# One pair of states of a selective scan gets its inputs from VectorE instead of TensorE

### Which function is being tuned?

```python
xn = layernorm(x) * (1 + scale) + shift
x_in, z = split(xn @ in_proj_w.T)
u = silu(causal_depthwise_conv(x_in, 4 taps))
dt_r, B, C = split(u @ x_proj_w.T, [64, 16, 16])
dt = softplus(dt_r @ dt_proj_w.T + dt_proj_b)
A = -exp(A_log)
for t in range(512):                      # for each inner channel and state
    h = h * exp(dt[t] * A) + (dt[t] * u[t]) * B[t]
    y[t] = sum over the states of h * C[t]
out = x + gate * (((y + u * D_param) * silu(z)) @ out_proj_w.T)
```

### What does the change do?

In the first three batches the pair of states 8 and 9 (set 4, `WIDE`) of each chunk gets its scan inputs from DVE: two multiplies of dt*u with rows of B that a load has broadcast to all partitions of SBUF (`b_rep`). PE, the diagonal tiles and their loads skip that set, and PSUM buffers are counted over the sets that remain. For each of these batches the two rows of B are stored to DRAM and loaded back behind the rows of C. The products dt*u of POOL and their transposes come chunk by chunk, 16 units apart, instead of soon after each other, so three buffers of transposed dt*u serve instead of six; the skip term of ACT moves to a later position.

```diff
     SET_BUFS = 4 // STATES
-    RS = SETS + 2
+    RS = SETS + 1
...
     RA, RH, RP = 6, 3, 4
-    RU, RT, RW = 2 * C, 2 * C, 6
+    RU, RT, RW = 2 * C, 2 * C, 3
...
+
+    WIDE = 4
...
         dbu_ready = sem("dbu_ready")
+        wide_ready = sem("wide_ready")
...
+
+        def wide(b, s):
+            return s == WIDE and b + 1 < BATCHES
...
+
+        pe_sets = [(b, c, s) for b in range(BATCHES) for c in range(C) for s in range(SETS) if not wide(b, s)]
+        set_no = {which: no for no, which in enumerate(pe_sets)}
+
+        def freed_by(no):
+
+            b, c, s = pe_sets[no - SET_BUFS]
+            return STATES * ((b * C + c) * SETS + s + 1)
...
             put(-83.8, "dve", "du", 0, 0)
-            for s in range(SETS):
-                put((-83.9, -83.7)[s] if s < 2 else STATES * (s - 2) - 0.3, "dve", "diag", s, 0)
+            for i, s in enumerate(s for s in range(SETS) if s != WIDE):
+                put((-83.9, -83.7)[i] if i < 2 else STATES * (i - 2) - 0.3, "dve", "diag", s, 0)
             for c in range(1, C):
-                put(5.5 + 2 * c, "pool", "dtu", c, 0)
-                put_shared(7.3 + 2 * c, "du", c, 0, 1.2)
+                put(PASS * (c - 1) + 7.5, "pool", "dtu", c, 0)
+                put_shared(PASS * (c - 1) + 10.5, "du", c, 0, 1.2)
...
             for c in range(C):
-                put(soft + 2 + 1.7 * c, "pool", "dtu", c, b)
-                put_shared(soft + 4 + 1.7 * c, "du", c, b, 1.2)
+                dtu_at = soft + 2 if c == 0 else b * U + PASS * (c - 1) + 7.5
+                put(dtu_at, "pool", "dtu", c, b)
+                put_shared(dtu_at + 3, "du", c, b, 1.2)
...
             for s in range(SETS):
-                put(front + 48 + 0.1 * s if s < 2 else front + 50 + 2 * (s - 2) + 2, "sp", "diag", s, b)
+                if not wide(b, s):
+                    put(front + 48 + 0.1 * s if s < 2 else front + 50 + 2 * (s - 2) + 2, "sp", "diag", s, b)
...
                 q = b * C + c
-                put(q * PASS - (8 if b > 0 else 3) if q > 0 else -4, "act", "skip", c, b)
+                put(q * PASS - 2.5 if q > 0 else -4, "act", "skip", c, b)
...
                 for s in range(SETS):
-                    no = q * SETS + s
-                    put(STATES * (no - SET_BUFS + 1) + 0.05 if no >= SET_BUFS else -3 + 0.1 * no, "pe", "dbu", b, c, s)
+                    if wide(b, s):
+                        put(q * PASS + STATES * s - 3.4, "dve", "wide", b, c)
+                        continue
+                    no = set_no[b, c, s]
+                    put(freed_by(no) + 0.05 if no >= SET_BUFS else -3 + 0.1 * no, "pe", "dbu", b, c, s)
...
         put(4, "sp", "zero")
+        for b in range(BATCHES - 1):
+            put(-0.9 if b == 0 else b * U - PASS + 2 * WIDE + 4, "sp", "load_b", b)
...
                 on.wait_ge(made["du"], q - 1)
+                if q - 2 < (BATCHES - 1) * C:
+                    on.wait_ge(wide_ready, STATES * (q - 1))
...
+
+        def make_wide(eng, on, b, c):
+            q = b * C + c
+            if c == 0:
+                on.wait_ge(b_loaded, 16 * (b + 1))
+            if q == 0:
+                on.wait_ge(dtu_dve, 1)
+            else:
+                on.wait_ge(dtu_pool, q)
+                on.wait_ge(scan_done, PASS * (q - 1) + STATES * (WIDE + 1))
+            for n in range(STATES):
+                eng.tensor_tensor(in_time(dbu_wide[:, n, :]), by_parts(dtu_of(c, b)), by_parts(b_rep[:, n, :]),
+                                  ALU.mult).then_inc(wide_ready, 1)
...
                         sp.dma_start(in_time(c_dram[b])[:, r], by_parts(xdbl[R + N:R + 2 * N, :])[:, r]).then_inc(c_stored, 16)
+                    if b + 1 < BATCHES:
+                        sp.dma_start(b_dram[b], xdbl[R + STATES * WIDE:R + STATES * (WIDE + 1), :]).then_inc(b_stored, 16)
+                elif what[0] == "load_b":
+                    b = what[1]
+                    sp.wait_ge(b_stored, 16 * (b + 1))
+                    if b > 0:
+                        sp.wait_ge(wide_ready, STATES * b * C)
+                    pair = b_dram[b].rearrange("n t -> (n t)").unsqueeze(0)
+                    sp.dma_start(b_rep[:].rearrange("p n t -> p (n t)"), pair.broadcast_to([P, STATES * T])).then_inc(b_loaded, 16)
...
                         sp.wait_ge(diag_scattered, 16 * b)
-                    if no >= RS:
-                        was = no - RS
-                        sp.wait_ge(dbu_ready, (was // SETS * C + C - 1) * SETS + was % SETS + 1)
+                    was = no - RS
+                    if was >= 0 and wide(was // SETS, was % SETS):
+                        was -= RS
+                    if was >= 0:
+                        sp.wait_ge(dbu_ready, set_no[was // SETS, C - 1, was % SETS] + 1)
...
                     q = b * C + c
-                    no = q * SETS + j
+                    no = set_no[b, c, j]
                     if c == 0 and b == 0:
-                        pe.wait_ge(diag_ready, j + 1)
+                        pe.wait_ge(diag_ready, no + 1)
...
                     if no >= SET_BUFS:
-                        pe.wait_ge(scan_done, STATES * (no - SET_BUFS + 1))
+                        pe.wait_ge(scan_done, freed_by(no))
...
                     if b == 1:
-                        act.wait_ge(diag_ready, SETS)
+                        act.wait_ge(diag_ready, SETS - 1)
...
                     if q >= RW:
-                        act.wait_ge(dbu_ready, SETS * (q - RW + 1))
+                        act.wait_ge(dbu_ready, set_no[(q - RW) // C, (q - RW) % C, SETS - 1] + 1)
...
                     i = 2 * g + n
-                    if i % STATES == 0:
-                        dve.wait_ge(dbu_ready, i // STATES + 1)
+                    by_pe = not wide(b, j)
+                    if n == 0 and by_pe:
+                        dve.wait_ge(dbu_ready, set_no[b, c, j] + 1)
+                    elif not by_pe:
+                        dve.wait_ge(wide_ready, (b * C + c) * STATES + n + 1)
...
                     dve.wait_ge(da_ready, i + 1)
-                    dbu = dbu_ps[i // STATES % SET_BUFS][:].rearrange("p (t n) -> p n t", n=STATES)[:, i % STATES, :]
+                    if by_pe:
+                        dbu = dbu_ps[set_no[b, c, j] % SET_BUFS][:].rearrange("p (t n) -> p n t", n=STATES)[:, n, :]
+                    else:
+                        dbu = dbu_wide[:, n, :]
...
                                                 ALU.mult).then_inc(prod_last, 1)
+                elif what[0] == "wide":
+                    make_wide(nc.vector, dve, *what[1:])
...
```

### What does the profiler show before the change?

How to read it: one execution, slowest core, us unless ns; L and a number is a source line. 1 busy time by engine, 2 the same in 40 slices (tenths; PEclk the granted TensorE clock), 3 DMA queues, 4 the chain that set the end, 5 groups by cost and what they waited for, 6 DMA issues and landing times.

```text
span 440.2 us, 9048 instructions
## 1 busy us (share of the span) xinstructions
PE 421.7 (96%) x3652; PEld 310.1 (70%) x3652; DVE 360.3 (82%) x385; ACT 297.3 (68%) x425; POOL 325.8 (74%) x164
## 2 busy tenths in 40 slices
PE   8996999889999999999999999999999999999995
PEld 6543776667777867667877766667877777788774
DVE  3467988987887889898887789898876898899974
ACT  3459987596888654596888754486896677476520
POOL 2014796688799856687899967658789898799970
PEclk9999999999999999999999999999999999999999
DMA  8509610000376400020256500020237700010001
GB/s 278 187 3 323 251 49 1 0 1 5 40 245 202 142 1 24 1 73 4 25 159 217 180 1 1 25 73 0 7 109 230 236 4 24 23 52 1 1 1 48
DMA packets 29176, 35.79 MB, mean 81 GB/s; under 512 B 15184, under 2 KB 18000, under 8 KB 29136
## 3 DMA queue, kind: packets, MB, share of 16 engines
q1 hardware_dynamic: 29136, 35.23, 25.6%
HBM read 30.80 MB, written 4.42 MB: 80 GB/s over the span
## 4 chain that ended last, share of the span: by engine, by line
PE 85%; DVE 6%; ACT 4%; issue 3%; POOL 1%; DVEq 0%; POOLq 0%; ACTq 0%
PE dbu_ps L710 28%; PE y_ps L723 25%; PE work_ps L627 6%; PE work_ps L665 6%; PE work_ps L623 4%; DVE h L959 4%; PE work_ps L632 4%; PE work_ps L648 2%; PE y_ps L690 2%; PE work_ps L573 2%; PE work_ps L656 2%; DVE u L922 1%; PE work_ps L660 1%; POOL prod L550 1%; PE work_ps L616 1%
## 5 line engine op out<-in xcount | busy, mean ns | idle before, releaser
L550 POOL TENSOR_TENSOR prod<-h,c_rep 128x1024 f32<-128x1024 f32 x127 | 299.9, 2374 | 75.4 <-DVE h L959 73.5
L959 DVE TENSOR_TENSOR_SCAN h<-d_a,dbu_ps 128x512 f32<-128x512 f32 x256 | 296.4, 1204 | 50.2 <-PE dbu_ps L710 48.3
L860 ACT ACTIVATE d_a<-dt,a_neg 128x512 f32<-128x512 f32 x256 | 175.9, 718 | 60.4 <-DVE h L959 59.9
L710 PEld LDWEIGHTS dbu_ps<-diag,dtu_rows 64*128 64x128 f32 x2048 | 125.3, 187 | 56.3 <-issue 37.7
L710 PE MATMUL dbu_ps<-diag,dtu_rows 64*128 64x128 f32 x2048 | 148.4, 284 | 6.3 <-DVE h L959 5.2
L723 PE MATMUL y_ps<-ident,prod 128*128 128x128 f32 x1024 | 137.4, 278 | 0.0
L723 PEld LDWEIGHTS y_ps<-ident,prod 128*128 128x128 f32 x1024 | 111.9, 141 | 23.8 <-issue 12.1
L665 PE MATMUL work_ps<-yg_cols,w_out 128*128 128x512 f32 x64 | 33.0, 602 | 2.0 <-ACT yg_cols L842 2.0
L627 PE MATMUL work_ps<-w_z,xn 128*128 128x512 f32 x60 | 30.9, 605 | 0.7 <-ACT dt L828 0.7
L922 DVE SCALAR_TENSOR_TENSOR u<-work_ps,vec,u 128x511 f32<-128x511 f32 (+2 forms) x36 | 26.5, 737 | 5.9 <-ACT u L809 5.6
L623 PE MATMUL work_ps<-xn,w_x 128*128 128x512 f32 x48 | 25.5, 612 | 0.0
(11 more groups left out here) (102 smaller groups left out, 266.7 us busy)
## 6 DMA issues: line engine op xcount, KB each, us to landing
c_rep<-c_dram SPq DMA_DIRECT2D x32, 512.0 KB, 4.6
diag<-diag_dram SPq DMA_DIRECT2D x48, 128.0 KB, 3.9
x_sb<-in_x_rows SPq DMA_DIRECT2D x4, 512.0 KB, 3.7
xt_sb<-in_x_cols SPq DMA_DIRECT2D x4, 512.0 KB, 3.7
diag_dram<-diag SPq DMA_DIRECT2D x16, 128.0 KB, 7.6
out_cols<-xt_sb SPq DMA_DIRECT2D x8, 256.0 KB, 2.0
diag<-in_ada_w SPq DMA_DIRECT2D x3, 512.0 KB, 6.2
w_x<-in_in_x_w SPq DMA_DIRECT2D x1, 512.0 KB, 6.7
```

The costliest lines, as they stand in the source:

```text
L550: nc.gpsimd.tensor_tensor(prod[:, g % RP].rearrange("p n t -> p (n t)"), h[:, g % RH].rearrange("p n t -> p (n t)"), c_rep[:, j, :], ALU.m ...
L710: op = nc.tensor.matmul(bank[:, k * P:(k + 1) * P], lhsT=rows[lane, k, :], rhs=diag[lane, (b * SETS + j) % RS, k].rearrange("p t n -> p (t ...
L860: nc.scalar.activation(d_a[:, i % RA, :], dt[:, q % RT, :], ACT.Exp, scale=a_neg[:, a_col:a_col + 1]).then_inc(da_ready, 1)
L959: nc.vector.tensor_tensor_scan(h[:, g % RH, n, :], d_a[:, i % RA, :], dbu, 0.0, ALU.mult, ALU.add).then_inc(scan_done, 1)
```

### How fast was the old version?

| | before |
|---|---|
| median of the timed runs | 442.53 us |
| the profiled execution's own time | 442.19 us |
| its span in the profile | 440.2 us |
| PE busy | 421.7 us (96%) |
| PE weight loads (PEld) busy | 310.1 us (70%) |
| DVE busy | 360.3 us (82%) |
| POOL busy | 325.8 us (74%) |
| ACT busy | 297.3 us (68%) |
| the scans on DVE | 256, 1204 ns each |

### What happened to the run time?

The kernel now needs 4.8% more time.

The kernel took 464.09 us (median of 4 runs, 460.96 to 467.16) against 442.71 us before: the ratio is 1.0483, with a 95% interval from 1.0423 to 1.0543. It is 21.4 us slower, where 3.5 us faster was forecast, and lies outside the range of 432 to 447 us.

What follows compares the result with a forecast made beforehand. TensorE (PE) was taken to bound the kernel, with DVE bounding some stages. 442.5 - 7 (PE's sets) + 3 (DVE-bound stages) + 0.5 (first multiply's wait) = 439 us, range 432 to 447.

Steps and rivals of the forecast that it cites:

- The scans stay: On DVE: the scans were taken as unchanged by the change, with no time added for them.
- What PE gives back: Three PE-bound stages with nearly two chunks each, 1.16 us per set left out: 7 us less.
- The multiplies' own waiting: On DVE: each pair of new multiplies costs 1.3 us plus about 1 us of waiting for POOL.
- the stages in which DVE is the last to finish: DVE-bound stages: 2.3 us for each of two chunks fills the 5 us free; 1 us lost in each, 3 us.
- POOL would be pushed back: On POOL: its work is delayed by some of the multiplies' waiting; no separate size given.
- The moved dt*u costs nothing: The products dt*u, made at later places, were put at no cost.
- The first row of B: The first multiply comes behind eight loads of 512 KB and may wait 0.5 us.
- The way to be slower: Multiplies and POOL's products block each other in all twelve chunks, DVE losing 2.3 us, POOL 1.3 us: 449.5 us; slower 0.26.

### Why was the prediction wrong?

**The main cause.** The scans of the moved pair of states now read both inputs from SBUF, and such a DVE instruction waits until a running POOL instruction that reads SBUF as well, mostly a product, is done. A scan took 2140 ns this way and 1201 ns with one input in PSUM, 22.5 us more for 24 scans. Of the 24, 18 began under a POOL instruction and ended 1.08 to 1.09 us after it; the other six took 1.19 to 1.21 us. With everything else of the change in place and PE making all sets, the kernel took 469.6 us with these scans reading SBUF and 448.0 us with them reading PSUM: this one operand costs 21.6 us, as much as the whole loss of 21.4 us. Step by step from the kernel before: 442.4 us, plus 4.2 for the work that the change moves along (dt*u made chunk by chunk, the later skip term, fewer buffers, the loads of B), plus 1.5 for the multiplies, plus 21.6 for the scans' operand, less 5.5 for the sets that PE leaves out, gives the 464.1 us of the changed kernel. Each step was measured on top of the ones before it; in another order the shares could differ.

**The step that failed** was "The scans stay." The prediction put the 256 scans down as unchanged. It saw that a DVE instruction with two SBUF operands waits for POOL (the making of a diagonal tile took 1.66 us instead of 0.67 us, begun under a POOL multiply), and applied this to the multiplies, which the diff adds, and not to the scans, whose line in the diff changes only the place of an operand. The Trainium skill, "SBUF — State Buffer", section "Who interferes with whom", says that a DVE instruction with two SBUF inputs contends with a GpSimd instruction that reads SBUF. The traces agree, for the scan too: one begun at 135.19 us under a product ended 1.09 us after it, and the fastest of them, at 1185 ns, was as fast as from PSUM. The same page of the Trainium skill, in the same section, says of such a lock: "Issue order, not op shape, decides who blocks." The trace agrees in both directions: that scan waited for the product ahead of it, and a product begun at 108.71 us, during a scan from SBUF, took 3.29 us instead of 2.36.

**What PE gives back: right within the noise.** 7 us were forecast for the sets that PE no longer makes. With PE's set work put back beside everything else, the kernel took 469.6 instead of 464.1 us, which is 5.5 us, give or take 3. With one operand of the multiplies and of the scans in PSUM, so that neither waits for POOL (what these scans compute is left out), the kernel took 440.0 us, 6.5 us less than the 446.5 us of the moved work alone, multiplies included. Even without these waits the gain was small: 440.0 us against the 443.0 us of the kernel before, measured beside it.

**The multiplies' own waiting: right, and their price on the path was overestimated.** A pair was forecast at 1.3 us plus 1 us of waiting. It took 2 x 1.08 = 2.2 us, against 2 x 0.69 us without the lock, so 0.8 us of waiting. 3 us were allowed for the stages in which DVE is the last to finish; the multiplies alone, their result unread, cost 1.5 us. That POOL would be pushed back was right too, but by the scans: POOL was busy 333.9 us with them reading SBUF and 325.7 us with them reading PSUM, multiplies in both.

**"The moved dt*u costs nothing": wrong by 4 us.** The prediction put this term at nothing without a reason. With the schedule, the buffers and the loads of the change, but every set made by PE and no multiplies, the kernel took 446.5 against 442.4 us. PE waited 4.7 us for transposed rows of dt*u that ACT had only just copied; before, they had been made well ahead. That the 4 us come from this wait was read from the rows and not tested by itself.

**The first row of B: right.** 0.5 us of waiting was forecast for the first multiply, and it waited 0.5 us for its load.

**The way to be slower** that the prediction named, multiplies and products locking each other out for 449.5 us, had the right mechanism on the wrong instruction, and too small a price. The price was too small because costs on DVE do not add up here. On the kernel before, scans from SBUF alone (1815 ns each, DVE busy 13.7 us longer) cost 3.5 us; the multiplies alone cost 1.5 us; the scans from SBUF on top of the multiplies cost 21.6 us. DVE's idle time, the span less the busy time, fits this. It was 84.8 us with the moved work alone and 66.3 us with the multiplies, which took most of their 20 us from it. With the scans from SBUF as well it was 65.9 us: hardly anything more came out of it, and nearly all of the additional 22.7 us of busy time went onto the span. The scans' waits were also longer there than on the kernel before (0.94 against 0.6 us each), as they met POOL's products differently, so the two prices are not of the same amount of waiting.

**What stays open** is how much of the loss runs through PE's clock. In the changed kernel the clock was at its lower level at times (0.87 on average from 84 to 110 us, where it had been 1.00), after stretches in which DVE was busy and PE short of work: from 84 to 91.5 us PE was busy 4.5 of 7.5 us and DVE 7.5. A set then took 2.08 us instead of 1.16 us. The clock averaged 0.977 over the 459.2 us of the span. 0.977 is a loss of 2.3% of full speed, so by this estimate at the most 0.023 x 459 = 10.6 us if PE was the last to finish in every such stretch. The low clock is mainly a consequence of the waits and not a second cause: it went back to 0.996 when only the scans' operand was moved to PSUM, with the same PE work. With PE given its old work again and the waits kept, it was 0.978 to 0.989 in four executions, against 0.966 to 0.977 in the changed kernel. So the smaller PE work has a small part in it. No run held the clock at 1.00 while keeping the waits, so the share was not measured.

### What carries over to other kernels?

When a change moves an operand from PSUM to SBUF, look at every instruction that reads it, also those that seem to stay as they are: here a DVE instruction whose inputs were both in SBUF waited out the POOL instruction that was reading SBUF, and a scan of 1.2 us beside products of 2.4 us became one of 2.1 us on average. Such waits are counted as busy time, so compare minimum, median and maximum of a group instead of its idle time. Keeping one input in PSUM freed both the scans and the multiplies from this. Moving only the multiplies' output there freed the scans that read it, but not the multiplies, whose inputs were still both in SBUF.

### What did the runs show that was not expected?

- Two costs of DVE that each nearly vanished in its idle time, 3.5 us and 1.5 us, took 23 us once they came together. DVE's idle time fell from 84.8 to 66.3 us with the multiplies and only to 65.9 us with the scans' waits: an engine's free time is a budget spent once.
- The multiplies' wait depends on where they stand in DVE's list: in the changed kernel, where most of them met no running product, the median was 686 ns; behind the scans that hand POOL its next product it was 2314 ns, with the same inputs.
- The lock works both ways: the products that began during a scan from SBUF took 3.27 to 3.29 us instead of 2.36.
- With PE making as many sets as before, its granted clock still averaged 0.978, and with the scans' operand in PSUM 0.996. What kept it down were mostly its gaps behind DVE, not the amount of its work.
